# Four-layer transformer kernel: x1 transposed and split in the last turns of the first attention, first query projections issued within the indexer

## The chip, the cores and the metric

The kernel runs on one core of a Trainium2 chip. The metric is the device time of one execution in microseconds (us). The engines are named as the profile names them: PE is TensorE (matmul), PEld its weight loads, DVE VectorE, ACT ScalarE, POOL GpSimd, SP SyncE, which here only issues DMAs.

## What is computed

Four layers with residual adds and layer norms, on 8 sequences of 256 tokens (2048 rows of 512, so 16 tiles of 128 rows):

```python
x = layernorm(x + sparse_attention(x))   # latent attention, 32 heads, top-128 mask from an indexer
x = layernorm(x + gated_ffn(x))          # 4-bit weights, 1376 wide, silu(gate) * up, then down
x = layernorm(x + gqa_attention(x))      # 32 query heads on 8 key heads
x = layernorm(x + adapted_linear(x))     # W + lora_B lora_A, column norm, magnitude
```

The change touches the first two. `x1` below is the output of the first layer norm, which the gated FFN reads transposed and split into a high and a low part (float32 as a sum of two fp32r values), so that each product is made of two or three matmuls.

## The kernel before

All order is written out by hand: one program for each engine, in order, with semaphores between them. The stages are called one after the other in each program: `tensor_index`, `tensor_attention`, `tensor_ffn`, `tensor_gqa`, and the same for the other engines.

**Indexer.** For each of 8 sequences it projects keys and queries, makes index scores and a top-128 mask, and makes the latents (`qh0`, `ql0`, `q1s` for queries, `latk`, `kT` for keys). In the last sequence the weights of the first group of 4 heads are folded on the side: `tensor_fold_q` and `tensor_fold_o` (L367, L375) with their halves on ACT and DVE (`scalar_fold_*`, `vector_fold_*`); `fold_pe` (ACT L814, DVE L1133) comes at the very end. PSUM bank 0 (`MISC`) takes the folds. Every engine then waits in `index_done` (L251) for the last latents, scores and masks, since the next stage's buffers (`work`) lie on top of the indexer's.

**Attention.** 8 groups of heads (c) times 16 tiles (t), N = 128 turns. Turn i of the loop does `scores(i)`, the transposition of the probabilities of i-2, `q_project(i+3)` and `o_project(i-4)`, and at odd i the product with the values of i-3 and i-2. `q_project(u)` (L385) is ten matmuls into bank 1 + u % 3; three of them stand ahead of the loop. DVE follows with `rotate` (L1289 to L1291), ACT with `q_latent` (L884), POOL adds (L1671), and only then can `scores(0)` (L417) start. In the last group DVE adds each tile's output to `X` and takes its layer-norm statistics (`vector_layer_norm`, L1160 and L1179 to L1181), POOL makes the reciprocal root (L1646), and DVE normalises (L1328) one turn later. Five turns run after the last scores, to empty the pipeline. At its end every engine waits in `attention_done` (L268), which asks for all 16 normalised tiles:

```python
def attention_done(eng):
    eng.wait_ge(sem("oproj"), N)
    eng.wait_ge(sem("attn_normed"), NT)
    eng.wait_ge(sem("pT"), N)
    ...
```

**FFN.** Four quarters of 4 tiles, in each 11 steps of 128 columns of gate and up. Ahead of the first step four tiles of x1 are transposed (PE L517), copied as high part (ACT L931) and as low part (DVE L1369). In the first quarter the 4-bit weights are also unpacked, three units a step: `nibbles` (DVE L1376), `less_zeros` (DVE L1387), `whole` (ACT L939) or, for the down weights, `weight` (POOL L1701), `weight_hi` (ACT L935), `weight_lo` (POOL L1705). SP loads the packed units into a ring of three. `products` (PE L538, L539) makes 8 matmuls for gate or up in banks 0 to 3, which ACT (L950) and DVE (L1394) scale and sum; the products of the first step wait for all four tiles of x1.

Of the kernel before, what the change touches and what calls it, by code (L numbers as in the profile page):

```python
# [17 lines left out]
P = 128  # L18
# [54 lines left out]
def build_in(nc, ctx, a, out):  # L73
# [36 lines left out]
    qh0 = sb(attn, "qh0", [P, NT, P], F32R)  # L110
    ql0 = sb(attn, "ql0", [P, NT, P], F32R)
    q1s = sb(attn, "q1s", [P, NT, P], F32R)
    latk = sb(attn, "latk", [P, NT, P])
    kT = sb(attn, "kT", [P, NT, P])
# [11 lines left out]
    wt_pe = sb(attn, "wt_pe", [P, 2, HC * ROPE])  # L126

# [48 lines left out]
    d16 = [sb(ffn, f"d16{i}", [P, 512], F16) for i in range(3)]  # L176
    wtmp = sb(ffn, "wtmp", [P, D])
    cdiag = wtmp[:].rearrange("p (k n) -> p k n", k=KT)
    colnorm = sb(ffn, "colnorm", [P, D])
    nib = sb(ffn, "nib", [P, 512], U16)  # L180
    ints = sb(ffn, "ints", [P, 2, FM, KT, P], F32R)
    mag = sb(ffn, "mag", [P, KT])
    ccol = sb(ffn, "ccol", [P, KT])
    gs16 = sb(ffn, "gs16", [P, 2, FM, KT], F16)
    gs = sb(ffn, "gs", [P, 2, FM, KT])
    Wdh = sb(ffn, "Wdh", [P, FM, D], F32R)
    Wdl = sb(ffn, "Wdl", [P, FM, D], F32R)
    x1h = sb(ffn, "x1h", [P, KT, QUARTER], F32R)
    x1l = sb(ffn, "x1l", [P, KT, QUARTER], F32R)
# [78 lines left out]
    def attention_done(eng):  # L268
        eng.wait_ge(sem("oproj"), N)
        eng.wait_ge(sem("attn_normed"), NT)  # L270
        eng.wait_ge(sem("pT"), N)
        eng.wait_ge(sem("oT"), N // 2)
        eng.wait_ge(sem("prob"), N)

# [3 lines left out]

    def tensor_index():
# [100 lines left out]

    def tensor_attention():

        def q_project(u):  # L385
            p, hp = divmod(u, 2)
            c, b = divmod(p, B)
            w = c % 2
            if b == 0 and hp == 0:
                pe.wait_ge(sem("fold_q"), 2 * c + 2)  # L390
                pe.wait_ge(sem("fold_pe"), 2 * c + 2)
            if u >= 3:
                pe.wait_ge(sem("q_abs"), u - 2)
                pe.wait_ge(sem("q_turned"), u - 2)
            hi, lo, rest = (q[:, 2 * b:2 * b + 2, :].rearrange("p a n -> p (a n)") for q in (qh0, ql0, q1s))
            for h in (2 * hp, 2 * hp + 1):
                out_ = PS[:, QB + u % 3, h % 2 * S:(h % 2 + 1) * S]
                cols = slice(h * P, (h + 1) * P)
                pe.matmul(out_, Wh0[w][:, cols], hi, start=True, stop=False)
                pe.matmul(out_, Wl0[w][:, cols], hi, start=False, stop=False)  # L400
                pe.matmul(out_, Wh0[w][:, cols], lo, start=False, stop=False)
                pe.matmul(out_, Wh1[w][:, cols], rest, start=False, stop=False)
                m = pe.matmul(out_, Wl1[w][:, cols], rest, start=False, stop=True)  # L403
            m.then_inc(sem("qproj"), 1)
# [56 lines left out]
        for u in range(3):  # L461
            q_project(u)
        for i in range(N + 5):
# [3 lines left out]
            if c + 1 < NC:  # L467
                if t in (4, 6):
                    tensor_fold_q(c + 1, t // 6, misc_free)
                    misc_free = (sem("fold_q"), 2 * (c + 1) + t // 6 + 1)  # L470
                if t in (10, 12):
                    tensor_fold_o(c + 1, t // 12, misc_free)
                    misc_free = (sem("fold_o"), 2 * (c + 1) + t // 12 + 1)
            if 2 <= i < N + 2:
                p_transpose(i - 2)
            if i + 3 < N:
                q_project(i + 3)
# [9 lines left out]
        attention_done(pe)  # L487
# [21 lines left out]
    def tensor_ffn():  # L509

        def x1_transpose(t):
            if t >= 4 and t % 4 < 2:
                pe.wait_ge(sem("y_act"), 2 * (2 * FM * (t // 4) - 1) + t % 4 + 1)
            elif t >= 4:
                pe.wait_ge(sem("y_dve"), 2 * (2 * FM * (t // 4) - 1) + t % 4 - 1)
            for k in range(KT):
                m = pe.transpose(PS[:, YB + t % 4, k * P:(k + 1) * P], X[:, t, k * P:(k + 1) * P], ident[:])  # L517
            m.then_inc(sem("x1T_ps"), 1)

        def products(s, kind):  # L520
# [4 lines left out]
            for k in range(KT):  # L525
                if m == 0 and kind == 0:
# [11 lines left out]
                pe.matmul(PS[:, YB + k, :], ints[:, kind, m, k, :], x1h[:, k, :], start=True, stop=False)  # L538
                pe.matmul(PS[:, YB + k, :], ints[:, kind, m, k, :], x1l[:, k, :], start=False,  # L539
# [25 lines left out]
        for t in range(4):  # L565
            x1_transpose(t)
# [256 lines left out]
    def scalar_index():  # L823
# [26 lines left out]
        def folds(b, g):  # L850
            if b == B - 1 and g < 2:
                scalar_fold_q(0, g)
            elif b == B - 1:
# [20 lines left out]
        scalar_fold_pe(0)  # L874
        index_done(act)

    def scalar_attention():
# [29 lines left out]
        for i in range(N + 5):  # L907
            c, t = divmod(i, NT)
            if c + 1 < NC:
# [14 lines left out]
        attention_done(act)  # L924

    def scalar_ffn():

        def x1_transposed(t):
            act.wait_ge(sem("x1T_ps"), t + 1)
            bank = PS[:, YB + t % 4, :].rearrange("p (k n) -> p k n", k=KT)  # L930
            act.activation(x1h[:, :, (t % 4) * P:(t % 4 + 1) * P], bank, ACT.Copy).then_inc(sem("x1h"), 1)  # L931
# [4 lines left out]

        def whole(m, kind):
            act.wait_ge(sem("diff"), unit_at[(kind, m)] + 1)
            act.activation(ints[:, kind, m, :, :].rearrange("p k n -> p (k n)"), d16[kind][:],  # L939
                           ACT.Copy).then_inc(sem("ints"), 1)  # L940
# [35 lines left out]
        whole(0, 0)  # L976
        for t in range(4):
            x1_transposed(t)
        whole(0, 1)
        act.wait_ge(sem("unit_scales"), 1)  # L980
        for q in range(4):
            for m in range(FM):
                s = q * FM + m
                if q and m == 0:
                    for t in range(4 * q, 4 * q + 4):
                        x1_transposed(t)
# [7 lines left out]
                if q == 0 and m + 1 < FM:  # L994
                    whole(m + 1, 0)
                silu(s)
                if q == 0 and m + 1 < FM:
                    whole(m + 1, 1)
# [184 lines left out]
    def vector_index():  # L1183
# [56 lines left out]
        def folds(b, g):  # L1240
            if b == B - 1 and g < 2:
                vector_fold_q(0, g)
            elif b == B - 1:
# [33 lines left out]
        vector_fold_pe(0)  # L1277
        index_done(dve)

    def vector_attention():  # L1280
# [45 lines left out]
        def normalise(t):  # L1326
            dve.wait_ge(sem("ln_rstd"), t + 1)
            dve.tensor_scalar(X[:, t, :], X[:, t, :], mv[:, t % 4, 0:1], rstd[:, t % 4, :], ALU.subtract,  # L1328
                              ALU.mult).then_inc(sem("attn_normed"), 1)

# [3 lines left out]
        for i in range(N + 5):  # L1334
# [25 lines left out]
    order = [u for m in range(FM) for u in (m, FM + m, 2 * FM + m)]  # L1360
    unit_at = {divmod(u, FM): n for n, u in enumerate(order)}

    def vector_ffn():

        def x1_transposed(t):
            dve.wait_ge(sem("x1h"), t + 1)
            bank = PS[:, YB + t % 4, :].rearrange("p (k n) -> p k n", k=KT)
            cols = slice((t % 4) * P, (t % 4 + 1) * P)
            dve.tensor_tensor(x1l[:, :, cols], bank, x1h[:, :, cols].bitcast(F32), ALU.subtract).then_inc(sem("x1T"), 1)  # L1369

        def nibbles(n):
            i = n % RING
            dve.wait_ge(sem(f"unit{i}"), 32 * (n // RING + 1))
            if n >= 1:
                dve.wait_ge(sem("diff"), n)
            dve.tensor_scalar(nib[:], qpack[i], nib_par[:, 0:1], nib_par[:, 1:2], ALU.bitwise_and,  # L1376
                              ALU.logical_shift_right).then_inc(sem("nib"), 1)

        def less_zeros(n):
            (kind, m), i = divmod(order[n], FM), n % RING  # L1380
            dve.wait_ge(sem("nib"), n + 1)
            if m:
                if kind == 2:
                    dve.wait_ge(sem("weight"), m)
                else:
                    dve.wait_ge(sem("ints"), 2 * (m - 1) + kind + 1)
            dve.tensor_tensor(d16[kind][:], nib[:], zrep[i], ALU.subtract).then_inc(sem("diff"), 1)  # L1387
# [56 lines left out]
        for t in range(4):  # L1444
            x1_transposed(t)
        nibbles(2)
        less_zeros(2)
        for q in range(4):
            for m in range(FM):
                s = q * FM + m  # L1450
                unpack = q == 0 and m + 1 < FM
                if q and m == 0:
                    for t in range(4 * q, 4 * q + 4):
                        x1_transposed(t)
                scaled(s, 0, 2)
                if unpack:
                    nibbles(3 * m + 3)
                scaled(s, 0, 3)
                if unpack:
                    less_zeros(3 * m + 3)  # L1460
# [543 lines left out]
```

## Time and profile before

| what | value |
| --- | --- |
| median of 3 runs | 1847.69 us (1847.07 to 1848.2) |
| the profiled execution's own time | 1849.3 us |
| its span, first to last instruction | 1848.0 us |
| mean granted TensorE clock | 0.977 |
| busy: PE, PEld, DVE, ACT, POOL | 93%, 73%, 78%, 51%, 30% of the span |

### The profile page before, as it was taken

The numbers are of one execution on the slowest core, as the hardware profiler recorded it, in microseconds if no ns is written. First come the engines' busy times: TensorE is split into PE (matmuls) and PEld (weight loads), VectorE is DVE, ScalarE is ACT, GpSimd is POOL, SyncE is SP. The second block draws the span as 40 slices with busy tenths as digits, with TensorE's granted clock in tenths as the row PEclk, the third lists the DMA queues.
The fourth block names the chain that finished last, engine by engine and source line by source line (L and its number), as shares of the span: only waits on it lengthen the run. The fifth ranks groups of instructions, "written<-read, shape, count | busy, mean of one in ns | idle before, by whom it ended". The sixth has DMA issues, their size and how long they took to land.

```text
span 1848.0 us, 29044 instructions
## 1 busy us (share of the span) xinstructions
PE 1724.9 (93%) x9920; PEld 1344.0 (73%) x9920; DVE 1433.4 (78%) x3769; ACT 934.1 (51%) x2320; POOL 563.2 (30%) x441
## 2 busy tenths in 40 slices
PE   8999978999999999999997789999988999999986
PEld 7888867788888887888875566877765666666543
DVE  2888989888888788888897998788866766767753
ACT  2333325666666666666664665455534444444441
POOL 0000014444444444444554330111132212212222
PEclk9999988999999999999999999999997999999997
DMA  6000021101010101020000430010022221122200
GB/s 208 13 24 12 12 99 39 47 1 46 1 47 1 47 1 47 1 67 1 1 1 1 117 115 1 1 35 1 1 75 54 59 65 47 35 55 58 65 13 17
DMA packets 48157, 70.75 MB, mean 38 GB/s; under 512 B 7717, under 2 KB 28742, under 8 KB 48012
## 3 DMA queue, kind: packets, MB, share of 16 engines
q1 hardware_dynamic: 48012, 68.91, 12.9%
q8 instruction: 80, 1.31, 0.3%
q14 instruction: 65, 0.53, 0.1%
HBM read 45.26 MB, written 4.23 MB: 27 GB/s over the span
## 4 chain that ended last, share of the span: by engine, by line
PE 58%; DVE 19%; ACT 4%; issue 3%; POOL 1%; DVEq 0%; DMA 0%; ACTq 0%; POOLq 0%; SPq 0%
PE PS L417 9%; PE PS L440 4%; PE PS L429 4%; PE PS L455 3%; PE PS L700 3%; PE PS L456 3%; PE PS L457 3%; DVE gmax L1537 3%; PE PS L623 3%; PE PS L668 2%; PE PS L538 2%; PE PS L689 2%; DVE stat L1179 2%; PE PS L539 2%; DVE X L1160 2%
## 5 line engine op out<-in xcount | busy, mean ns | idle before, releaser
L1679 POOL TENSOR_TENSOR prob<-prob,rsum 128x512 f32<-128x512 f32 (+1 forms) x128 | 190.4, 1487 | 223.2 <-DVE rsum L1309 223.2
L892 ACT ACTIVATE prob<-prob,nmax 128x128 f32<-128x128 f32 (+1 forms) x512 | 225.2, 443 | 8.8 <-DVE nmax L1303 8.8
L1646 POOL TENSOR_TENSOR rstd<-stat,minus_half 128x1 f32<-128x1 f32 x64 | 37.4, 585 | 581.8 <-DVE stat L1181 581.8
L1671 POOL TENSOR_TENSOR qT<-r 64x512 f32<-64x512 f32 x128 | 162.8, 1272 | 156.4 <-DVE r L1291 155.1
L417 PE MATMUL PS<-kT,qT 128*128 128x128 f32 (+1 forms) x1024 | 197.5, 336 | 4.2 <-POOL qT L1671 2.6
L1068 ACT ACTIVATE gp<-PS 128x512 f32<-128x512 f32 x256 | 138.8, 596 | 107.8 <-PE PS L689 106.8
L417 PEld LDWEIGHTS PS<-kT,qT 128*128 128x128 f32 x1024 | 161.0, 193 | 44.0 <-issue 26.6
L1537 DVE TENSOR_REDUCE gmax<-PS 128x2 f32<-128x512 f32 x256 | 164.2, 683 | 29.6 <-PE PS L668 29.5
L899 ACT ACTIVATE pT<-PS 128x512 f32<-128x512 f32 (+1 forms) x128 | 104.1, 813 | 154.7 <-PE PS L429 153.8
L538 PE MATMUL PS<-x1h,ints 128*128 128x512 f32 x352 | 145.8, 414 | 21.8 <-ACT ints L939 13.2
L1303 DVE CUSTOM_DVE_ANT_0 prob<-PS,mask 128x128 f32<-128x128 f32 (+1 forms) x512 | 151.7, 353 | 17.5 <-PE PS L417 17.1
L539 PE MATMUL PS<-x1l,ints 128*128 128x512 f32 x352 | 140.7, 400 | 0.0
L1289 DVE TENSOR_TENSOR r<-PS,qrope 64x512 f32<-64x512 f32 x128 | 88.9, 695 | 54.2 <-PE PS L403 53.4
L299 PE MATMUL PS<-XT,wq_i 128*128 128x128 f32 x1024 | 118.4, 275 | 0.0
L299 PEld LDWEIGHTS PS<-XT,wq_i 128*128 128x128 f32 x1024 | 117.3, 192 | 0.7
L455 PE MATMUL PS<-Woh,oTh 128*128 128x512 f32 x256 | 103.3, 403 | 10.5 <-DVE oTl L1314 6.3
L429 PE MATMUL PS<-ident,prob 128*128 128x128 f32 x768 | 106.3, 275 | 3.4 <-POOL prob L1679 3.4
L884 ACT ACTIVATE qT<-PS 64x512 f32<-64x512 f32 x128 | 75.7, 591 | 63.3 <-PE PS L403 63.3
L538 PEld LDWEIGHTS PS<-x1h,ints 128*128 128x128 f32 x352 | 67.1, 191 | 55.6 <-ACT ints L939 21.0
L429 PEld LDWEIGHTS PS<-ident,prob 128*128 128x128 f32 x768 | 89.4, 142 | 22.5 <-issue 11.7
L668 PE MATMUL PS<-ks,qs 96*128 96x512 f32 x256 | 92.3, 435 | 12.2 <-DVE gmax L1537 11.2
L456 PE MATMUL PS<-Wol,oTh 128*128 128x512 f32 x256 | 101.3, 396 | 0.0
(198 smaller groups left out, 4336.4 us busy)
## 6 DMA issues: line engine op xcount, KB each, us to landing
wt_o<-in_o_w SPq DMA_DIRECT2D x8, 1024.0 KB, 8.7
qs<-qhi SPq DMA_DIRECT2D x64, 128.0 KB, 2.3
packed<-in_qpack SPq DMA_DIRECT2D x33, 128.0 KB, 2.4
packed<-zeros SPq DMA_DIRECT2D x33, 128.0 KB, 3.1
XT<-in_xT SPq DMA_DIRECT2D x8, 512.0 KB, 3.5
wq_i<-in_wq_i SPq DMA_DIRECT2D x4, 1024.0 KB, 9.2
wt_qn<-in_qnT SPq DMA_DIRECT2D x8, 512.0 KB, 3.5
X<-in_x SPq DMA_DIRECT2D x4, 1024.0 KB, 10.0
```

What stands on the lines that cost most here:

```text
L299: m = pe.matmul(PS[:, 1 + n % 2, h * P:(h + 1) * P], wq_i[:, k, (4 * g + h) * ID:(4 * g + h + 1) * ID], XT[b % 2][:, k, P:S], start=(k == ...
L417: m = pe.matmul(bank[:, h, 0:nk], qT[i // 2 % 2][:, h, j * P:(j + 1) * P], keys, start=True, stop=True)
L429: m = pe.transpose(PS[:, PTB + blk, s * P:(s + 1) * P], prob[i % 3][:, h, blk * P:(blk + 1) * P], ident[:])
L455: pe.matmul(PS[:, MISC, :], hi, Woh[w][:, q, :], start=(q == 0), stop=False)
L456: pe.matmul(PS[:, MISC, :], hi, Wol[w][:, q, :], start=False, stop=False)
L538: pe.matmul(PS[:, YB + k, :], ints[:, kind, m, k, :], x1h[:, k, :], start=True, stop=False)
L539: pe.matmul(PS[:, YB + k, :], ints[:, kind, m, k, :], x1l[:, k, :], start=False, stop=True).then_inc(sem("y"), 1)
L892: ins = act.activation(p, p, ACT.Exp, bias=nmax[i % 3][:, h:h + 1], scale=-1.0, accum_out=psum_[i % 3][:, h:h + 1])
L1303: ins = dve.tensor_tensor_reduce(prob[i % 3][:, h, 0:nk], bank[:, h, 0:nk], mask, -QSCALE, 3.0e38, ALU.add, ALU.min, nmax[i % 3][:, h:h + 1])
L1537: dve.tensor_reduce(gmax[t % 2][:, :, p2, g], PS[:, GS + a_, :].rearrange("p (h n) -> p h n", h=2), AX.X, ALU.max, negate=True).then_inc(s ...
L1671: pool.tensor_tensor(qT[p % 2][KVR:P, 2 * hp:2 * hp + 2, :], r1[u % 2][KVR:P], r2[u % 2][KVR:P], ALU.add).then_inc(sem("q_pe"), 1)
L1679: pool.tensor_tensor(p, p, rsum[i % 3][:].unsqueeze(2).broadcast_to([P, HC, nk]), ALU.mult).then_inc(sem("prob"), 1)
```

## The change

- At the indexer's end, `fold_pe` of the first group moves behind the second `fold_q` on ACT and DVE; `q_project` becomes `tensor_q_project`, and its first three calls are issued inside the indexer: two between the last index scores and the last `fold_o`, the third after the last latents are transposed.
- At the attention's end, `attention_done` goes away. The transposition of the first four tiles of x1, its two copies, the units 0 and 1 of the unpacking and the copy of the scales are issued in turns N to N+2 of the attention's loop, on other banks (1, 2, 3, 1). The first products wait for the last tile's add (`attn_added`) instead of its norm; the norms of the last two tiles move into the FFN's first step. SP waits for the end of group 7 only before it loads the scales.
- The move of `fold_pe` is the same on ACT and DVE.
- Buffers are placed in another order, and `ints` is laid out by step first, so that what is written early lies on nothing that is still read.

```diff
@@ def tensor_index
             for g in (2, 3):
                 head_scores(b, g)
+                if b == B - 1 and g == 3:
+                    tensor_q_project(0)
+                    tensor_q_project(1)
                 folds(b, g)
         latents_T(NT - 1)
+        tensor_q_project(2)
         index_done(pe)
@@ def tensor_q_project
+        if u == 2:
+            pe.wait_ge(sem("relu"), 8 * B - 3)
...
+    def x1_bank(t):
+        return YB + (1 + t % 3 if t < 4 else t % 4)
+
+    def x1_transpose(t):
+        if t == 0:
+            pe.wait_ge(sem("q_abs"), N)
+            pe.wait_ge(sem("q_turned"), N)
+        elif t == 3:
+            pe.wait_ge(sem("x1T"), 1)
+        elif t == 4:
+            pe.wait_ge(sem("attn_normed"), NT)
+        if t < 4:
+            pe.wait_ge(sem("attn_normed"), t + 1)
...
@@ def tensor_attention
-        for u in range(3):
-            q_project(u)
         for i in range(N + 5):
...
+            if i == N + 1:
+                x1_transpose(1)
             if 2 <= i < N + 2:
                 p_transpose(i - 2)
+            if i == N:
+                x1_transpose(0)
+            elif i == N + 2:
+                x1_transpose(2)
+                x1_transpose(3)
...
-        attention_done(pe)
@@ def products
+                if s == 0 and kind == 0 and k == 0:
+                    pe.wait_ge(sem("attn_added"), NT)
@@ def scalar_attention
+            if i == N + 1:
+                scalar_x1_transposed(1)
             if 2 <= i < N + 2:
                 p_transposed(i - 2)
+            if i == N:
+                scalar_x1_transposed(0)
+                scalar_whole(0, 0)
+            elif i == N + 1:
+                scalar_whole(0, 1)
+            elif i == N + 2:
+                scalar_x1_transposed(2)
+                scalar_x1_transposed(3)
@@ def vector_index
                 vector_fold_q(0, g)
+                if g:
+                    vector_fold_pe(0)
...
         latents_T(NT - 1)
-        vector_fold_pe(0)
@@ def vector_attention
             if 1 <= i <= N:
                 divide(i - 1)
             done = i - 5 - (NC - 1) * NT
-            if 0 <= done < NT:
-                normalise(done)
+            if i == N + 1:
+                vector_nibbles(1)
+                vector_less_zeros(1)
+            if 0 <= done < NT - 2:
+                vector_attn_normalise(done)
+            if i == N:
+                vector_nibbles(0)
+                vector_less_zeros(0)
+            elif i == N + 2:
+                vector_x1_transposed(2)
+                vector_x1_transposed(3)
             if i + 3 < N:
                 rotate(i + 3)
             if 4 <= i < N + 4:
                 o_project(i - 4)
+            if i == N:
+                vector_x1_transposed(0)
+                dve.wait_ge(sem("gs16"), 16)
+                dve.tensor_copy(gs[:], gs16[:]).then_inc(sem("unit_scales"), 1)
             if 2 <= i < N + 2 and i % 2:
                 attended(i // 2 - 1)
-        attention_done(dve)
+            if i == N + 1:
+                vector_x1_transposed(1)
@@ def vector_ffn
-        dve.wait_ge(sem("gs16"), 16)
-        dve.tensor_copy(gs[:], gs16[:]).then_inc(sem("unit_scales"), 1)
-        nibbles(0)
-        less_zeros(0)
-        nibbles(1)
-        less_zeros(1)
-        for t in range(4):
-            x1_transposed(t)
-        nibbles(2)
-        less_zeros(2)
+        vector_attn_normalise(NT - 2)
+        vector_nibbles(2)
+        vector_less_zeros(2)
...
                 if unpack:
                     less_zeros(3 * m + 3)
+                if s == 0:
+                    vector_attn_normalise(NT - 1)
@@ def gpsimd_ffn, weight
             if m:
                 pool.wait_ge(sem("weight_lo"), m)
+            else:
+                pool.wait_ge(sem("oproj"), N)
@@ def sync_ffn
-        attention_done(sync)
+        sync.wait_ge(sem("oproj"), (NC - 1) * NT)
         sync.dma_start(gs16[:], a["gs16"]).then_inc(sem("gs16"), 16)
...
+        sync.wait_ge(sem("oproj"), N)
         sync.dma_start(la[:], a["lora_A"]).then_inc(sem("lora"), 16)
```

## Rows read from the trace of the kernel before

**Rows 1.** The page, chain that ended last: share of the span by engine.

```profile
PE 58%; DVE 19%; ACT 4%; issue 3%; POOL 1%; DVEq 0%; DMA 0%; ACTq 0%; POOLq 0%; SPq 0%
```

**Rows 2.** Windows: stretch, busy us and instructions by engine, PE clock, DMA.

```profile
250.00:258.00 8.00, 4.50 (x20) 2.05 (x19) 7.28 (x24) 2.61 (x6) 0.69 (x1) 1.00 0.00 1
...
264.00:268.50 4.50, 4.30 (x20) 4.33 (x21) 1.71 (x4) 0.59 (x1) 0.00 (x0) 0.50 0.83 261
...
1019.90:1023.20 3.30, 3.26 (x8) 2.65 (x9) 0.96 (x3) 1.37 (x2) 1.15 (x1) 0.55 0.42 75
...
1040.00:1060.00 20.00, 16.07 (x68) 12.10 (x66) 19.75 (x37) 13.43 (x25) 5.92 (x4) 1.00 0.47 122
```

**Rows 3.** Timeline of PE where the indexer ends.

```profile
251.31 1.99 PE L312 MATMUL PS<-ikT,iqT 128*128 128x256 f32 x8
256.81 1.08 PE L379 MATMUL PS<-wt_o,wt_v 128*64 128x512 f32 x4 [3.50 <-DVE Wol L1126]
...
264.20 0.55 PE L399 MATMUL PS<-qh,Wh 128*128 128x256 f32 x1 [5.83 <-DVE Wl L1126]
```

**Rows 4.** Timeline of DVE, the last instructions of the indexer.

```profile
263.30 0.76 DVE L1126 TENSOR_TENSOR Wl<-wt_pe,Wh 128x256 fp32r<-128x256 f32 x2
```

**Rows 5.** The chain in order of time, into the attention: start, us, what.

```profile
266.81 0.69 DVE r L1289
...
271.14 1.27 POOL qT L1671
...
272.55 2.06 PE PS L417 x8
```

**Rows 6.** The chain in order of time, from the attention into the FFN.

```profile
1005.29 0.50 PE PS L455
...
1006.99 0.70 DVE X L1160
...
1010.15 0.61 DVE X L1160
...
1012.13 0.53 POOL rstd L1646
...
1013.29 1.64 DMA gs<-in_gs
1015.05 0.21 DVE gs L1439
...
1019.94 0.77 PE PS L538
...
1025.14 0.52 ACT ints L939
1025.68 1.28 ACT L955
```

**Rows 7.** Timeline of PE, last turns of the attention and transposition of x1.

```profile
997.60 0.50 PE L455 MATMUL PS<-Woh,oTh 128*128 128x512 f32 x1 [0.85 <-DVE oTl L1314]
...
1013.33 3.26 PE L517 MATMUL PS<-ident,X 128*128 128x128 f32 x16 [3.87 <-issue]
```

**Rows 8.** Groups of DVE, 996 to 1021 us: count, busy, mean ns, idle before.

```profile
L1328 DVE TENSOR_SCALAR X<-X,mv,rstd 128x512 f32<-128x512 f32 x5 | 2.7, 539 | 2.3 <-POOL rstd L1646 2.2
L1369 DVE TENSOR_TENSOR x1l<-PS,x1h 128x512 fp32r<-128x512 f32 x4 | 2.5, 682 | 0.3 <-ACT x1h L931 0.3
L1314 DVE TENSOR_TENSOR oTl<-PS,oTh 128x512 fp32r<-128x512 f32 x2 | 1.4, 686 | 0.2 <-ACT oTh L903 0.2
L1387 DVE TENSOR_TENSOR d<-nib,packed 128x512 f16<-128x512 uint16 x3 | 1.3, 425 | 0.1
L1376 DVE TENSOR_SCALAR nib<-packed,nib_par 128x512 uint16<-128x512 uint16 x3 | 1.2, 407 | 0.1
```

**Rows 9.** Timeline of DVE: tile 12's add, and an unpacking beside a busy POOL.

```profile
999.30 0.69 DVE L1160 TENSOR_TENSOR X<-X,PS 128x512 f32<-128x512 f32 x1 [1.24 <-PE PS L457]
...
1038.83 1.17 DVE L1387 TENSOR_TENSOR d<-nib,packed 128x512 f16<-128x512 uint16 x1
```

**Rows 10.** Timeline of POOL in the same two places.

```profile
997.71 2.11 POOL L1679 TENSOR_TENSOR prob<-prob,rsum 128x1024 f32<-128x1024 f32 x1 [0.37 <-DVE rsum L1309]
...
1038.55 1.16 POOL L1701 TENSOR_TENSOR wtmp<-d,packed 128x512 f32<-128x512 f16 x1 [0.46 <-POOL Wdl L1705]
```

More of the change, by code:

```diff
@@ L266, in held_free, with tensor_q_project @@
             eng.wait_ge(sem("down_part"), (FM - 1) * q + m + 1)
[L268 to L273, printed above, removed]
     def products_done(eng):
         eng.wait_ge(sem("y"), 8 * (LAST + 1))
+    order = [u for m in range(FM) for u in (m, FM + m, 2 * FM + m)]
+    unit_at = {divmod(u, FM): n for n, u in enumerate(order)}
+    def tensor_q_project(u):
+        p, hp = divmod(u, 2)
+        c, b = divmod(p, B)
+        w = c % 2
+        if b == 0 and hp == 0:
+            pe.wait_ge(sem("fold_q"), 2 * c + 2)
+            pe.wait_ge(sem("fold_pe"), 2 * c + 2)
+        if u == 2:
+            pe.wait_ge(sem("relu"), 8 * B - 3)
+        if u >= 3:
+            pe.wait_ge(sem("q_abs"), u - 2)
+            pe.wait_ge(sem("q_turned"), u - 2)
+        hi, lo, rest = (q[:, 2 * b:2 * b + 2, :].rearrange("p a n -> p (a n)") for q in (qh0, ql0, q1s))
+        for h in (2 * hp, 2 * hp + 1):
+            out_ = PS[:, QB + u % 3, h % 2 * S:(h % 2 + 1) * S]
+            cols = slice(h * P, (h + 1) * P)
+            pe.matmul(out_, Wh0[w][:, cols], hi, start=True, stop=False)
+            pe.matmul(out_, Wl0[w][:, cols], hi, start=False, stop=False)
+            pe.matmul(out_, Wh0[w][:, cols], lo, start=False, stop=False)
+            pe.matmul(out_, Wh1[w][:, cols], rest, start=False, stop=False)
+            m = pe.matmul(out_, Wl1[w][:, cols], rest, start=False, stop=True)
+        m.then_inc(sem("qproj"), 1)
     def tensor_index():
@@ L381, in tensor_fold_o @@
         m.then_inc(sem("fold_vo"), 1)
-    def tensor_attention():
[L385 to L404, printed above, removed]
+    def x1_bank(t):
[10 more added lines that the diff above has]
+            pe.wait_ge(sem("attn_normed"), t + 1)
+        elif t % 4 < 2:
+            pe.wait_ge(sem("y_act"), 2 * (2 * FM * (t // 4) - 1) + t % 4 + 1)
+        else:
+            pe.wait_ge(sem("y_dve"), 2 * (2 * FM * (t // 4) - 1) + t % 4 - 1)
+        for k in range(KT):
+            m = pe.transpose(PS[:, x1_bank(t), k * P:(k + 1) * P], X[:, t, k * P:(k + 1) * P], ident[:])
+        m.then_inc(sem("x1T_ps"), 1)
+    def tensor_attention():
         def scores(i):
@@ L509, in tensor_ffn @@
     def tensor_ffn():
[L511 to L518, printed above, removed]
         def products(s, kind):
@@ L873, in scalar_index, with scalar_x1_transposed, scalar_whole @@
         latents_T(NT - 1)
-        scalar_fold_pe(0)
         index_done(act)
+    def scalar_x1_transposed(t):
+        act.wait_ge(sem("x1T_ps"), t + 1)
+        bank = PS[:, x1_bank(t), :].rearrange("p (k n) -> p k n", k=KT)
+        act.activation(x1h[:, :, (t % 4) * P:(t % 4 + 1) * P], bank, ACT.Copy).then_inc(sem("x1h"), 1)
+    def scalar_whole(m, kind):
+        act.wait_ge(sem("diff"), unit_at[(kind, m)] + 1)
+        act.activation(ints[:, m, kind, :, :].rearrange("p k n -> p (k n)"), d16[kind][:],
+                       ACT.Copy).then_inc(sem("ints"), 1)
     def scalar_attention():
@@ L994, in scalar_ffn @@
                 if q == 0 and m + 1 < FM:
-                    whole(m + 1, 0)
+                    scalar_whole(m + 1, 0)
                 silu(s)
                 if q == 0 and m + 1 < FM:
-                    whole(m + 1, 1)
+                    scalar_whole(m + 1, 1)
                 if q == 0:
@@ L1276, in vector_index, with vector_x1_transposed, vector_nibbles, vector_less_zeros @@
         latents_T(NT - 1)
-        vector_fold_pe(0)
         index_done(dve)
+    def vector_x1_transposed(t):
+        dve.wait_ge(sem("x1h"), t + 1)
+        bank = PS[:, x1_bank(t), :].rearrange("p (k n) -> p k n", k=KT)
+        cols = slice((t % 4) * P, (t % 4 + 1) * P)
+        dve.tensor_tensor(x1l[:, :, cols], bank, x1h[:, :, cols].bitcast(F32), ALU.subtract).then_inc(sem("x1T"), 1)
+    def vector_nibbles(n):
+        i = n % RING
+        dve.wait_ge(sem(f"unit{i}"), 32 * (n // RING + 1))
+        if n >= 1:
+            dve.wait_ge(sem("diff"), n)
+        dve.tensor_scalar(nib[:], qpack[i], nib_par[:, 0:1], nib_par[:, 1:2], ALU.bitwise_and,
+                          ALU.logical_shift_right).then_inc(sem("nib"), 1)
+    def vector_less_zeros(n):
+        (kind, m), i = divmod(order[n], FM), n % RING
+        dve.wait_ge(sem("nib"), n + 1)
+        if m:
+            if kind == 2:
+                dve.wait_ge(sem("weight"), m)
+            else:
+                dve.wait_ge(sem("ints"), 2 * (m - 1) + kind + 1)
+        dve.tensor_tensor(d16[kind][:], nib[:], zrep[i], ALU.subtract).then_inc(sem("diff"), 1)
+    def vector_attn_normalise(t):
+        dve.wait_ge(sem("ln_rstd"), t + 1)
+        dve.tensor_scalar(X[:, t, :], X[:, t, :], mv[:, t % 4, 0:1], rstd[:, t % 4, :], ALU.subtract,
+                          ALU.mult).then_inc(sem("attn_normed"), 1)
     def vector_attention():
@@ L1463, in vector_ffn @@
                 if unpack:
-                    nibbles(3 * m + 4)
+                    vector_nibbles(3 * m + 4)
                 whole_sum(s, 0)
                 if unpack:
-                    less_zeros(3 * m + 4)
+                    vector_less_zeros(3 * m + 4)
                 scaled(s, 1, 2)
                 if unpack:
-                    nibbles(3 * m + 5)
+                    vector_nibbles(3 * m + 5)
                 scaled(s, 1, 3)
                 if unpack:
-                    less_zeros(3 * m + 5)
+                    vector_less_zeros(3 * m + 5)
                 if s:
```

80 lines of the change are left out of this document (20 added, 60 removed).

## The prediction

> **What bounds the kernel now.** I read the chain of waits on the page first. PE holds 58% of it and DVE 19% [rows 1], so a microsecond counts only where the chain runs through it, and the two places of the change have to be read one by one. For each I took the chain in order of time, then the timelines of PE, DVE and POOL around it.
>
> At the indexer's end PE is not the bound: between 250 and 258 us it is busy for 4.5 of 8 us, DVE for 7.28 [rows 2]. PE's last index scores start at 251.31; it then idles 3.5 us until DVE frees the fold bank, and 5.83 us more until DVE has written the last `fold_pe` half, at 264.06 [rows 3, 4]. Only then do the first query projections start, ten matmuls each at half clock (twenty take 4.3 us, clock 0.50 [rows 2]). DVE, which had been dense, idles until the first one is out and starts to rotate at 266.81. From there the chain is DVE, DVE, POOL at 271.14, first scores at 272.55 [rows 5].
>
> At the attention's end the chain goes PE output projection, DVE add and statistics, POOL root, DVE norm, tile after tile, to 1013.2 us. Then the barrier opens and everything that the FFN needs is serial: SP loads the scales (1.64 us plus the copy), DVE unpacks units, ACT and DVE split x1, and the first product starts at 1019.94 [rows 6]. Between the add of the last tile, at 1010.15, and that product lie 9.8 us, in which PE does nothing but sixteen transpositions [rows 6, 7].
>
> **First boundary, step by step.** `fold_pe` moves: DVE's 0.76 us [rows 4] is taken out at the end and put in behind the second `fold_q`. DVE is dense there, so all after it comes 0.76 later and the end stays at 264.06: worth nothing by itself. On ACT it falls into a stretch in which ACT is busy for a third of the time [rows 2]. Projections 0 and 1 are twenty matmuls: 4.3 us at half clock, about 2.2 to 2.4 at the full clock that stood there (1.00 in 250 to 258 [rows 2]). They go in at 253.2, when the scores are issued, and end by 255.6; PE's idle time until 256.81 hides them [rows 3]. Without that cover they would delay the last `fold_o` and with it the last latents, by up to 1.5 us at half clock. Projection 2 needs bank 3, which ACT has read by then, and falls into the 5.83 us of idle time. So when DVE passes `index_done` at 264.1 it rotates at once instead of at 266.81: 2.65 us gained. The rest of this chain (two rotations, POOL's add, the scores) keeps its length, since the first scores run at the low clock now and will again. The bounds: 0 if the following turns are paced by a colder PE (it now stands idle from about 261 to 270), 2.7 at most. I take 2.65, because DVE is what the chain shows from 266.81 on [rows 5]. SP's loads of X and of the next group's weights start at the same barrier as before, some 0.8 us later in time, and are used turns later.
>
> **Second boundary, step by step.** What goes away from the path is the norm of the last tile, the load of the scales, two units' unpacking, the split of x1 and the sixteen transpositions. What is left behind the last add is one wait. The question is how late the last add becomes, because DVE now does that work between the adds. PE's part is cheap: a tile's four transpositions are 0.8 us at 1.2 GHz (3.26 for sixteen [rows 7]), half of that at full clock, in gaps such as the 0.85 us ahead of 997.60 [rows 7] and the one ahead of 1005.29. ACT's copies fall into its idle time.
>
> DVE's list, from the add of tile 12, which started at 999.30 [rows 9]. A tile costs DVE 1.9 us from the start of its add to the end of its statistics (1010.15 to POOL's start at 1012.13 [rows 6], less the handover). So: tile 12, 1.9; low part of x1 tile 0, 0.68; scales, 0.21; unit 1, 0.41 + 0.43; norm 12, 0.54; tile 13, 1.9; `oTl`, 0.69; x1 tile 1, 0.68; norm 13, 0.54; x1 tiles 2 and 3, 1.36; sum 9.3, at most, since neighbours overlap by up to 0.07 each (a norm may instead wait for POOL's root, but 0.85 us of other work now lies in that gap) [rows 6, 8]. The add of tile 14 then starts at 1008.6 instead of 1006.99, and ends at 1009.3. It frees bank 0, so PE's last output projection follows, 1.70 us from PE's start to DVE's add (1005.29 to 1006.99 [rows 6]): last add 1011.0 to 1011.7, first product at about 1011.8. Against 1019.94 that is 8.1 us; with all overlaps counted, 8.9.
>
> The other bound is in unit 0: `nibbles` and `less_zeros` stand where DVE's idle time before 999.30 begins, at about 998.05 [rows 9], inside POOL's division of 997.71 to 999.82 [rows 10]. Free, they take 0.85 us and end before PE's result at 999.30: hidden by DVE's idle 1.24 us [rows 9]. But beside POOL's product at 1038.55 a `less_zeros` took 1.17 us instead of 0.43 and ended 0.3 after POOL did [rows 9, 10]. If that holds here, unit 0 ends at 1000.2 to 1000.4, the add of tile 12 starts 1.05 us late, and the gain is 7.1. POOL itself is not hurried by anything: its last division feeds `o_project(127)`, which has slack now. I take 7.9, between 7.1 and 8.9. The Trainium skill, SBUF — State Buffer, section "Who interferes with whom", says that such a DVE instruction with two SBUF inputs, or in a 2-port mode, is blocked for the whole POOL instruction if POOL came first. By that rule both parts of unit 0 would wait, the gain be 7.1 and the time 1837.9; the trace agrees for the 1.17 us row.
>
> Behind the first product nothing new is late. DVE has 1.2 us of the last statistics, the norm of tile 14 (0.54) and unit 2 (0.83) to do: 2.6 us, while six of the eight first matmuls, at the 0.41 of rows 2, need 2.5 us before DVE has anything to scale. The norm of tile 15 (0.54) delays the gate sum, but ACT then loads a table for 1.28 us ahead of its use [rows 6], which hides it. Units 3 and 4 are loaded earlier than needed. POOL's first `weight` waits for unit 2 as before. So the shift reaches the repeating steps of the first quarter unchanged, give or take 0.4 us.
>
> **The sum.** 2.65 + 7.9 = 10.55 us. The profiled execution (1849.3 by its own time, span 1848.0) would become 1838.7; it stood 1.6 above the median, so the median becomes 1847.69 - 10.55 = 1837.1.
>
> **The rivals.**
> - *The first gain is eaten.* PE enters the attention after a longer idle time and at half clock, and the first turns, which alternate between PE and DVE, are then paced by PE. For it: 264 to 268.5 ran at 0.50. Against: the chain there is DVE's. Loses 1.5 to 2.65: 1838.6 to 1839.8. Chance 0.13.
> - *DVE becomes the bound in the last turns.* Every inserted DVE piece waits for its partner (ACT's copy, POOL's root, POOL's port) instead of filling a gap, and the last add comes 2 to 5 us later than in my list. For it: the list has no idle time left in it. Gain of the second boundary 3 to 6, time 1839 to 1842. Chance 0.15.
> - *The split was hidden anyway.* If the first quarter were paced by loads and not by the start of the products, both gains would vanish there: 1847.7. Against: its chain has no DMA but the scales'. Chance 0.04.
> - *Slower.* The first quarter needs PE at full clock: 28 matmuls a step (16 of products, 12 of down) fill some 6.6 us of an 8 us step. With clock 1.00 it holds, busy 16 of 20 us [rows 2]. If the new start left PE at the low level in those steps, each would need 28 x 0.41 = 11.5 us, 3.5 us more; from the third such step on the kernel loses more than the 10.5 us that it gains, and with five it is at 1854. Against: 1023 onwards recovered at once after a longer pause. Chance 0.04.
> - *More than forecast*, if the products start at full clock and no port is blocked: 12 to 13, 1835. Chance 0.04. My forecast keeps 0.60.
>
> **How the numbers follow.** About 0.2%, 3.7 us, is what a measurement can tell from no change. Faster by more than that: 0.60 + 0.13 + 0.15 + 0.04 = 0.92, less 0.01 for a bad meeting of two rivals: 0.91. Within: 0.05. Slower: 0.04. The bounds of the forecast alone give 2.65 + 7.1 to 2.65 + 8.9, 1836.1 to 1837.9, with the 0.4 either way 1835.7 to 1838.3. The range for 8 in 10 takes in the first rival, most of the second and the better case: 1834.3 to 1841.3.
>
> **What the profile after would show.** First rotation of DVE at about 264.1 and first scores at about 269.9; PE's first twenty projection matmuls at 253 to 256. In the last turns, two microseconds and a half earlier than the times above: no idle time of DVE over 0.5 us between the add of tile 12 and that of tile 14; a long `less_zeros` if POOL's division blocks it; the first product 0.2 us after the last add, and 3.3 us of low clock or less. The prediction is wrong if first scores move by less than 1.5 us, if the last add comes later than 1010 us in the new time, or if the distance from the first product to the end, 828 us now, changes by more than 1 us.

## The result

The changed kernel takes 1838.47 us (median of 4 runs, 1837.21 to 1840.64) beside 1847.95 us for the kernel before. The ratio over all these runs is 0.9944, 95% interval 0.9932 to 0.9956: 10.3 us faster, with 8.1 and 12.6 as the ends (the two medians alone lie 9.5 us apart, since one of the four runs before took 1852.71). The forecast was 10.55.

**The profile after, first boundary.** Timeline of PE, to be held against [rows 3]:

```profile
252.23 0.47 PE L293 MATMUL PS<-qh,Wh 128*128 128x256 f32 x1
...
256.75 1.08 PE L402 MATMUL PS<-wt_o,wt_v 128*64 128x512 f32 x4 [1.80 <-DVE Wol L1150]
...
259.21 0.28 PE L297 MATMUL PS<-q1s,Wl 128*128 128x256 f32 x1
269.23 2.04 PE L440 MATMUL PS<-kT,qT 128*128 128x128 f32 x8 [9.73 <-POOL qT L1702]
```

Twenty projection matmuls fill 1.7 of the 3.5 us that PE stood idle ahead of the last fold, ten more end at 259.5, and then PE has nothing to do for 9.7 us. The chain in order of time, to be held against [rows 5]:

```profile
263.50 0.69 DVE r L1343
...
267.82 1.27 POOL qT L1702
269.09 0.14 issue
269.23 2.06 PE PS L440 x8
```

DVE goes from the last latents (its copy ends at 263.21) to its first rotation without waiting for PE. First scores come 3.32 us earlier, counted from the start of the span; 0.73 of that stood there already at 240 us, before anything that was changed, so the change itself brought 2.59.

**Second boundary.** Timeline of DVE, to be held against [rows 8, 9]:

```profile
994.75 1.99 DVE L1316 TENSOR_SCALAR nib<-packed,nib_par 128x512 uint16<-128x512 uint16 x1
996.77 0.43 DVE L1327 TENSOR_TENSOR d<-nib,packed 128x512 f16<-128x512 uint16 x1
997.12 0.68 DVE L1184 TENSOR_TENSOR X<-X,PS 128x512 f32<-128x512 f32 x1
...
1003.26 0.68 DVE L1309 TENSOR_TENSOR x1l<-PS,x1h 128x512 fp32r<-128x512 f32 x1
1003.86 0.54 DVE L1331 TENSOR_SCALAR X<-X,mv,rstd 128x512 f32<-128x512 f32 x1
1004.31 1.28 DVE L1309 TENSOR_TENSOR x1l<-PS,x1h 128x512 fp32r<-128x512 f32 x2
1005.51 0.67 DVE L1184 TENSOR_TENSOR X<-X,PS 128x512 f32<-128x512 f32 x1
...
1008.00 0.69 DVE L1184 TENSOR_TENSOR X<-X,PS 128x512 f32<-128x512 f32 x1 [0.61 <-PE PS L480]
```

DVE has no idle time worth naming from 994.3 to 1007.4: the pieces that lay behind the barrier now lie between the adds. `nibbles` of unit 0 takes 1.99 us instead of 0.41. POOL's line points at the cause, which an experiment below tests: its division runs from 994.48 to 996.59, and `nibbles` ends 0.15 us later. PE's lines show what DVE's list feeds:

```profile
994.48 2.11 POOL L1710 TENSOR_TENSOR prob<-prob,rsum 128x1024 f32<-128x1024 f32 x1 [0.37 <-DVE rsum L1363]
```

```profile
1006.33 0.47 PE L478 MATMUL PS<-Woh,oTh 128*128 128x512 f32 x1 [1.27 <-DVE X L1184]
...
1008.78 0.47 PE L558 MATMUL PS<-x1h,ints 128*128 128x512 f32 x1 [0.83 <-issue]
```

The first product starts 0.1 us behind the last add and at full clock (0.23 from one matmul to the next, where before it was 0.42 to 0.43), 11.16 us earlier than in [rows 6].

**Where it came from and where some of it went.** The span can be cut at points that all kernels have: ACT's copy of the 31st query block (start of the last sequence's second half), first scores (PE), the 62nd `oTh` copy (ACT, still in the repeating turns), first product (PE), last silu product (DVE, silu(gate) times up of the FFN's last step), last root (POOL). Lengths in us, one profiled execution each:

| kernel | start to copy | to first scores | to `oTh` 62 | to first product | to last silu product | to last root |
| --- | --- | --- | --- | --- | --- | --- |
| before | 240.01 | 32.54 | 715.16 | 32.23 | 332.65 | 492.22 |
| changed | 239.28 | 29.95 | 715.24 | 24.31 | 332.77 | 493.03 |
| foldpe_only | 241.49 | 32.58 | 712.67 | 32.31 | 332.90 | 492.44 |
| first_only | 241.27 | 29.97 | 713.52 | 32.17 | 333.46 | 492.19 |
| second_only | 240.98 | 32.55 | 712.86 | 24.33 | 332.89 | 492.96 |
| barrier_back | 239.03 | 29.97 | 715.16 | 27.36 | 333.90 | 493.28 |
| unit0_early | 239.94 | 29.96 | 715.24 | 23.71 | 332.87 | 493.58 |
| dve_twice | 241.74 | 29.96 | 715.36 | 25.86 | 333.70 | 490.59 |
| act_twice | 241.23 | 29.96 | 715.16 | 24.33 | 330.40 | 492.91 |
| pool_norms | 240.42 | 29.95 | 715.14 | 23.92 | 333.28 | 493.55 |
| before_warm | 239.65 | 33.27 | 713.02 | 32.22 | 333.64 | 493.17 |
| first_warm | 242.50 | 30.00 | 713.03 | 32.26 | 333.48 | 492.95 |
| after_warm | 240.85 | 29.98 | 713.04 | 24.31 | 331.91 | 492.56 |
| best_warm | 242.00 | 29.96 | 713.03 | 23.31 | 330.28 | 493.34 |

The second and the fourth length repeat to 0.15 us wherever the code is the same, so they can be read from one execution. The others move by 2 to 3.5 us between kernels that are alike there, which goes with timed intervals as wide as these. In the first two rows: 0.73 from the first column (not the change's), 2.59 and 7.92 from the two boundaries, 0.08 given back between them and 0.93 behind them, together 10.2, as the span has it (1848.0 to 1837.8).

### The profile page after: what moved, and what is told of

Its sections match the earlier page's. It is cut to its first block, busy times and chain, and to the rows that moved or that the text cites. A ratio compares the mean times of both kernels' runs of the same rounds, so it can differ in the third digit from the quotient of the medians.

```text
span 1837.8 us, 29035 instructions
## 1 busy us (share of the span) xinstructions
PE 1721.5 (94%) x9920; PEld 1340.6 (73%) x9920; DVE 1434.4 (78%) x3769; ACT 934.1 (51%) x2320; POOL 564.0 (31%) x441
## 4 chain that ended last, share of the span: by engine, by line
PE 61%; DVE 18%; ACT 3%; issue 3%; POOL 1%; DVEq 0%; ACTq 0%
PE PS L440 9%; PE PS L463 4%; PE PS L452 4%; PE PS L478 3%; PE PS L718 3%; PE PS L479 3%; PE PS L558 3%; PE PS L480 3%; DVE gmax L1568 3%; PE PS L559 3%; PE PS L641 3%; PE PS L686 2%; PE PS L707 2%; DVE stat L1203 2%; DVE X L1184 2%
```

## The experiments

All ratios are to the kernel before on the same chip.

**The two halves alone.** `first_only` is the kernel before with the first half, `second_only` the changed kernel without it.

> Kernel before with the first half of the change alone (fold_pe moved, three query projections within the indexer). Theory (each half shifts its own chain, and the shifts add): first scores 2.5 to 2.7 us earlier against the end of the indexer, and the same shift at the end of the kernel; total 0.13 to 0.15% faster, about 1845.3. Rival (the first half only looks good at the first scores and is eaten by PE at half clock in the next turns): total within 1 us of before. Rival (the halves help each other): under 1.5 us here, and the rest only with the second half.

> Changed kernel with the first half undone (fold_pe and the three projections back behind the indexer). Theory: first product 7.9 us nearer to the indexer's end than before, total 7.3 to 8.2 us faster than before, about 1840. Rival (the second half is worth less without the first): under 6 us.

Measured: first_only 0.9997 (0.9988 to 1.0006), 0.6 us, with ends of 1.1 us slower and 2.2 us faster, from 10 runs. second_only 0.9960 (0.9946 to 0.9974), 7.4 us (4.8 to 10.0). In the profiles each boundary is as short as in the changed kernel, 29.97 and 24.33 us, with the other untouched: as shifts of their own chain they add. But the time of first_only doesn't show its 2.6 us: its total fits the rival "eaten" better than the theory, and the interval leaves the 2.6 out by a little. From second_only to the changed kernel, which has the first half on top, the ratio falls from 0.9960 to 0.9944, 2.9 us, with intervals that overlap.

**fold_pe alone.**

```diff
                 vector_fold_q(0, g)
+                if g:
+                    vector_fold_pe(0)
...
-        vector_fold_pe(0)
```

> Kernel before with nothing but fold_pe moved behind the second fold_q on ACT and DVE. Theory (DVE is dense there, the 0.76 us is only moved): last latents 0.76 us later, DVE's last indexer instruction ends at the same time, first scores within 0.2 us of before. Rival (the fold at the end was itself the cost): first scores 0.7 us earlier.

Measured, in one run: 32.58 us to first scores, 32.54 before. The last latents come 0.67 us later, counted from the 31st query block. The timeline of DVE has them last, and then the same kind of wait for PE (2.92 us, 2.76 before):

```profile
265.12 0.29 DVE L1230 TENSOR_TENSOR q1s<-PS,qtmp 64x128 fp32r<-64x128 f32 x1
268.34 0.69 DVE L1291 TENSOR_TENSOR r<-PS,qrope 64x512 f32<-64x512 f32 x1 [2.92 <-PE PS L403]
```

So the move brings nothing by itself. It only lets PE start early; the 2.59 come once the projections use that.

**The barrier put back**, with the early split kept. The cut shows DVE's norms and PE's barrier; ACT, DVE and POOL get the same barrier, and the two norms leave the FFN's first step.

```diff
-            if 0 <= done < NT - 2:
+            if 0 <= done < NT:
                 vector_attn_normalise(done)
...
+        attention_done(pe)
         for q in range(4):
```

> Changed kernel, with all 16 norms in the attention's loop again and the barrier of before on PE, ACT, DVE and POOL at its end; transposition and split of x1 and units 0 and 1 stay in the last turns. Theory (most of the second gain is the serial work taken out of the gap, the barrier itself costs only the last root and norm): first product about 3 us later than in the changed kernel, total 7 to 8 us faster than before. Rival (the barrier was the main cost, the split was mostly covered): first product 5 us or more later, total at most 5 us faster than before.

Measured: first product 3.05 us later, as expected, but 0.9973 (0.9963 to 0.9983), 5.0 us faster than before (3.1 to 6.8), where 7 to 8 was expected: the interval leaves that out. The chain shows a second price:

```profile
1010.88 0.56 DVE X L1340
1011.43 0.09 issue
1011.52 0.77 PE PS L565
1012.29 0.43 PE PS L566
...
1016.56 0.44 PE PS L566
```

The windows around it: stretch, busy us by engine, and the granted clock, third number from the right.

```profile
1005.90:1011.40 5.50, 1.64 (x6) 1.05 (x6) 3.72 (x9) 0.00 (x0) 1.10 (x2) 0.89 0.00 0
1011.50:1017.00 5.50, 5.48 (x13) 4.39 (x14) 3.27 (x8) 2.07 (x3) 1.15 (x1) 0.50 0.34 72
```

PE had been busy for 1.64 of 5.5 us, fell to the lower clock, and the first step's matmuls then run at 0.43 us apiece with PE as the bound, 1.0 us more to the first silu product and 1.1 to the last. With it some 6.1 us would be left (10.3 - 3.05 - 1.1), which the interval takes in; the rest of the missing 2 us is not found in this profile.

**Unit 0 out of POOL's way.**

```diff
+            if i == N:
+                vector_nibbles(0)
+                vector_less_zeros(0)
             if 1 <= i <= N:
                 divide(i - 1)
```

> Changed kernel with unit 0 (nibbles, less_zeros) issued ahead of the reciprocal of the last turn instead of behind the norm of tile 11, so that it runs before POOL's last division instead of beside it. Theory (POOL's division holds the port and costs DVE 1.0 us of the way to the last add): nibbles back at 0.41 us, add of tile 12 and all after it 0.7 to 1.1 us earlier, total 0.05% faster than the changed kernel. Rival (the way to the last add runs over POOL's division and the product with the values, which this edit delays by 0.85): no change or up to 0.8 us slower. Rival (DVE's 1.99 us is not POOL's doing): nibbles still near 2 us.

Measured: 0.60 us less to the first product. `nibbles` is back at its own length:

```profile
994.90 0.40 DVE L1316 TENSOR_SCALAR nib<-packed,nib_par 128x512 uint16<-128x512 uint16 x1
995.34 0.43 DVE L1327 TENSOR_TENSOR d<-nib,packed 128x512 f16<-128x512 uint16 x1
```

The total, 0.9946 (0.9934 to 0.9958), can't tell 0.6 us from nothing. So the division beside it is what cost `nibbles` 1.6 us in the changed kernel; the expectation calls what the two engines share the port. Of the 1.6, 1.05 reached the add of tile 12: it starts 12.64 us behind the 62nd `oTh` copy, against 11.60 in the kernel before and in this one. But only 0.6 is to be had by this order, where 0.7 to 1.1 was expected all the way: the gain is 1.04 at the add of tile 12, 0.91 at that of tile 13, 0.62 at that of tile 14. The first rival was right in part. POOL's division now starts 0.78 us later, and PE and DVE wait for what comes of it:

```profile
998.09 1.09 PE L452 MATMUL PS<-ident,prob 128*128 128x128 f32 x8 [0.95 <-POOL prob L1710]
...
1002.71 0.69 DVE L1368 TENSOR_TENSOR oTl<-PS,oTh 128x512 fp32r<-128x512 f32 x1 [0.20 <-ACT oTh L932]
```

**Who sets the last add.** Two copies are written twice, on DVE or on ACT:

```diff
+        if t in (0, 1):
+            dve.tensor_tensor(x1l[:, :, cols], bank, x1h[:, :, cols].bitcast(F32), ALU.subtract).then_inc(sem("extra"), 1)
+            dve.wait_ge(sem("extra"), t + 1)
         dve.tensor_tensor(x1l[:, :, cols], bank, x1h[:, :, cols].bitcast(F32), ALU.subtract).then_inc(sem("x1T"), 1)
```

> Changed kernel in which DVE writes the low part of x1 twice for tiles 0 and 1, with a wait in between: some 0.7 us more each, 1.4 in all, same values. Theory (DVE's list between the adds sets the last add): first product 1.3 to 1.5 us later. Rival (PE's output projections with their waits set it, DVE has slack): 0.5 us or less.

> Changed kernel in which ACT writes the high part of x1 twice for tiles 0 and 2, with a wait in between: some 0.6 us more each, same values. Theory (ACT has room in the last turns): first product within 0.2 us of the changed kernel. Rival (the handover PE to ACT to DVE sets the pace): 0.5 to 1.2 us later.

Measured, in one run each: 1.55 us later with DVE's two (1.43 of it at the add of tile 14), 0.02 with ACT's two. DVE's list is the bound, at the full price of each piece; ACT's copies are free. The late start had a price behind it too, as in the kernel with the barrier: in dve_twice PE's clock fell 1.2 us ahead of the first product, and the first silu product came 1.0 us later still.

**DVE's norms on POOL**, tiles 12 to 15.

> Changed kernel with the norms of tiles 12 to 15 given to POOL, right behind its roots, instead of DVE. POOL takes 2.08 us for such a norm elsewhere, DVE 0.54. Theory (DVE's list sets the last add, POOL is idle): two norms less on DVE ahead of the last add, first product 0.9 us earlier, if POOL's norm does not hold up DVE's unpacking; gain in total 0.9 to 1.8 us. Rival (the port between the two is the price): unit 1 and unit 2 wait for POOL's norms, up to 1.7 us each, and the total is the same or up to 2 us slower.

Measured: first product 0.39 us earlier, where 0.9 was expected, 0.9935 (0.9917 to 0.9953), which overlaps the changed kernel's. Two norms, 0.9 us, left DVE's list, but half comes back ahead of the first product, where a `less_zeros` beside POOL's norm takes 0.88 instead of 0.43 us, and the rest in the first step: the first silu product is no earlier. POOL and DVE:

```profile
1000.89 2.14 POOL L1724 TENSOR_SCALAR X<-X,mv,rstd 128x512 f32<-128x512 f32 x1
...
1013.63 1.16 POOL L1737 TENSOR_TENSOR wtmp<-d,packed 128x512 f32<-128x512 f16 x1
```

```profile
1001.11 0.88 DVE L1327 TENSOR_TENSOR d<-nib,packed 128x512 f16<-128x512 uint16 x1
...
1013.62 1.33 DVE L1316 TENSOR_SCALAR nib<-packed,nib_par 128x512 uint16<-128x512 uint16 x1
```

The Trainium skill, SBUF — State Buffer, section "Who interferes with whom", says that of a POOL instruction and a DVE instruction that needs the ports they share, the one issued first holds them for its whole length while the other waits. The 1.99 us row fits that: it starts 0.27 us behind POOL's division and ends 0.15 us behind its end. The 1.33 us row ends 0.16 us behind POOL's product too, but the two start within 0.01 us, too close to tell their order. The 0.88 us row does not fit: it ends at 1001.99, 1.04 us before POOL's norm does, so it was held up for 0.45 us but not until POOL was done. No run here shows why.

**PE kept busy.** The third column of the table has two kinds of rows, some 713 and some 715.2 us, and the difference arises before the scores of turn 6, most of it in turns 4 and 5: from first scores to those of turn 4 it is 20.63 us in the kernel before and 20.00 in second_only, to those of turn 6 36.41 and 34.11. The windows over the 36.5 us from first scores, in the kernel before, the changed one and second_only:

```profile
272.50:309.00 36.50, 30.68 (x177) 26.31 (x177) 31.69 (x108) 18.29 (x60) 14.56 (x11) 0.82 0.27 100
```

```profile
269.20:305.70 36.50, 30.77 (x176) 26.45 (x176) 31.59 (x108) 18.29 (x60) 14.55 (x11) 0.82 0.36 134
```

```profile
273.50:310.00 36.50, 30.50 (x191) 26.26 (x192) 33.97 (x114) 18.91 (x61) 15.85 (x12) 0.91 0.27 99
```

At 0.82 the clock was at its lower level again in turns 2 and 3 (282.2 to 289.0 us in the kernel before) and once more in turns 4 and 5 (299.3 to 302.7). To test that, filler matmuls go where PE is idle, in the kernel before, in first_only, in the changed kernel and in a version with two reorderings (unit 0 early, tile 3's low part behind the statistics of tile 14). The cut is first_warm's:

```diff
+    def tensor_filler(count, bank):
+        for _ in range(count):
+            pe.matmul(PS[:, bank, 0:S], qh0[:, 0, :], qh0[:, 0:2, :].rearrange("p a n -> p (a n)"), start=True, stop=True)
...
         tensor_q_project(2)
+        pe.wait_ge(sem("relu"), 8 * B - 2)
+        tensor_filler(70, 4)
         index_done(pe)
...
+            if i < 4:
+                tensor_filler((8, 10, 24, 6)[i], MISC)
```

> Kernel before plus filler matmuls of 256 columns whose results nobody reads, only where PE stands idle: 44 ahead of the first query projections, 20 behind them, 64 in turns 0 to 4 of the attention. Theory (PE falls to half clock in the idle time around the first turns, and what the first turns lose by it depends on when it falls): from first scores to the scores of turn 6 some 34 us or less, as against 36.41 in the profile before, clock 1.00 there, the three projections in 3.6 us instead of 5.5; total 2 to 4 us faster than before. Rival (the length of the first turns is DVE's alone): 36.4 again, total within 1 us.

> The first half of the change alone, plus filler matmuls: 70 behind the third projection, 64 in turns 0 to 4. Theory (the first half brings 2.6 us of its own, which a colder PE gives back in many executions): with the clock held, first scores 0.7 to 2 us earlier against the indexer's end than in the kernel before with fillers, first turns as long as there, total 0.7 to 2 us faster than that kernel. Rival (the clock has no part in it, first_only's small gain is noise): same total as first_only, 1848.

> Changed kernel plus the same fillers as first_warm. Theory: first scores to the scores of turn 6 34 us or less instead of 36.5, no stretch at half clock between the indexer's end and turn 6, total 2 to 4 us faster than the changed kernel. Rival: the fillers get in the way, or the half clock cost nothing: total the same or slower.

> Changed kernel plus the fillers, plus unit 0 ahead of the last reciprocal, plus the low part of x1 tile 3 behind the statistics of tile 14. Theory: adds 0.6 us (unit 0, as measured alone) and 0.3 to 0.5 us (tile 3 moves into DVE's wait for the last output projection) to after_warm: first product 8.8 to 9.1 us nearer to the turn of the 62nd oTh copy than before, total 1 us faster than after_warm. Rival (something else on the way to the last add takes over, such as POOL's division): no faster than after_warm.

Measured: the clock is held, 1.00 over the same stretch (after_warm),

```profile
270.80:307.30 36.50, 34.23 (x256) 30.86 (x254) 33.77 (x114) 18.89 (x61) 15.89 (x12) 1.00 0.36 132
```

and likewise in the other three. All four kernels take 34.3 us from first scores to those of turn 6 and 713.0 us in the third column: in the profiles the 2.1 to 2.3 us go with the clock. But the totals hardly move: before_warm 0.9995 (0.9987 to 1.0004), first_warm 0.9991 (0.9983 to 1.0000), after_warm 0.9947 (0.9933 to 0.9960), best_warm 0.9940 (0.9928 to 0.9953). The 2 to 4 us that were expected of the fillers don't show, but 2 us could hide in these intervals. Two rows of the table point at reasons, and neither is tested: ahead of the first scores the fillers cost before_warm 0.7 us, and second_only and foldpe_only had 712.7 to 712.9 without fillers, so some executions have nothing to win. first_warm reaches first scores 3.27 us before before_warm does, where 0.7 to 2 was expected; 0.7 of that is again what the fillers cost there. best_warm's first product is 1.00 us nearer than the changed kernel's, as expected (0.60 from unit 0, 0.40 from tile 3), its time 11.1 us under the kernel before (8.7 to 13.3): the shortest second boundary, though by time alone it isn't distinct from the changed kernel.

## Why the prediction was right

- **What bounds.** Both boundaries were serial chains with PE idle, and both shrank as read. Nothing between them changed.
- **fold_pe is worth nothing by itself**: shown, 32.58 against 32.54.
- **First half, 2.65 us**: 2.59 at the first scores, and 2.54 to 2.59 in all ten kernels that have it, without or with fillers. That the timed total keeps it is not shown: first_only gained 0.6 us (-1.1 to 2.2), and six of the seven kernels with early projections and no fillers had the long first turns (715.2), against one of three without. If that is more than chance, it is the rival "the first gain is eaten" in another form, by a clock that falls again in turns 2 to 5 rather than by the first scores. With three executions on one side it stays open how much of the 2.6 us an average execution loses. With the clock held, first_warm's median is 0.95 us under before_warm's, with intervals that overlap.
- **Second half, 7.9 us**: 7.92 to the first product, and 7.92 still at the first silu product. That the value was hit to 0.02 is luck. The prediction took 7.9 between two bounds, 7.1 (no overlaps, unit 0 held up) and 8.9 (all overlaps, unit 0 free), and gave no working for the value between. What the run shows is one part of each, all overlaps and unit 0 held up (8.9 less 1.05 is 7.85). Unit 0 was held up in full, 1.05 us at the add of tile 12, just as the bound had it. The list from that add to the add of tile 14 took 8.39 us (997.12 to 1005.51), where the sum had 9.3 at most, since each piece starts up to 0.09 us before the row of the one before ends. It was `nibbles` that was held up, not `less_zeros`, of which the prediction expected the long row; the length lost is the same. That DVE's list sets the last add is shown by dve_twice and act_twice.
- **Behind the first product** the forecast was a shift that stays, give or take 0.4 us. The first products ran at full clock, but the first silu product lies 11.70 us behind the first of them as it did before (11.71): in that step PE now waits for DVE and ACT (0.66 us ahead of 1013.23). From the first to the second silu product it took 8.82 us instead of 8.27, and 0.55 us were lost. PE had stood idle for 3.00 us ahead of the third step, its clock fell, and the step began at the lower level:

```profile
1023.55 0.80 PE L558 MATMUL PS<-x1h,ints 128*128 128x512 f32 x1 [3.00 <-ACT ints L903]
```

```profile
1024.00:1032.00 8.00, 7.65 (x28) 5.81 (x27) 7.16 (x13) 4.30 (x9) 2.94 (x2) 0.84 0.36 103
```

All nine kernels with the second half have a low stretch of 3.4 us there. In six of them the clock falls 2.7 to 3.3 us behind the first silu product, and the step takes 8.8 us; in three (act_twice, after_warm, best_warm) it falls 3.6 to 4.5 us behind it, and the step takes 7.97. The five kernels without the second half take 8.27 to 8.34, whether the clock falls there or not. So an execution with the second half can lose 0.55 us here or gain 0.3, and what decides between them is not shown.

In the profiled execution the loss had shrunk to 0.1 us by the last silu product, and another 0.8 was lost by the last root, which kernels with the same code there differ by too. The prediction called itself wrong if the distance from first product to end changed by more than 1 us. It changed by 0.93 (828.06 to 828.99), just inside, but the sign could not have told much: the five kernels with the old second half have 828.1 to 830.0 there.
- **The rivals.** "DVE becomes the bound in the last turns" had the mechanism right, since DVE has no idle time left, but not its price. "Slower" by a cold PE happened in one step and not in each: 0.55 us in the third step, and 1.0 in the first step of barrier_back and dve_twice. "More than forecast" got one of its two conditions, products at full clock, and nothing came of it.

## What to carry to other kernels

At a boundary between stages, price the serial work in the gap piece by piece, then price it again where it goes: here DVE, with no idle time left, charged each moved piece in full, and ACT, with idle time, nothing. Look at what its neighbour on the shared port does at that moment, for an unpacking beside a POOL product took 1.99 us instead of 0.41; another order cured that, but gave back only 0.6 us, since POOL's own product then came later and others waited for it. Where 2 us are at stake in 1840, read lengths between points that all versions share, since the rest of the kernel moves by more than that from run to run.

## What the runs showed of the hardware

- A DVE `tensor_scalar` on 16-bit data beside a running POOL instruction took 1.99 us (changed kernel), 1.33 or 0.60 us (pool_norms) instead of 0.41, and ended 0.15 to 0.16 us behind POOL each time. A `tensor_tensor` on 16-bit data took 1.17 us (kernel before) or 0.88 us (pool_norms) instead of 0.43; the first ended 0.29 us behind POOL, the second 1.04 us ahead of POOL's end.
- PE fell to the lower clock behind idle stretches: after 1.64 us of work in 5.5 us the next 5.5 us ran at 0.50 (barrier_back), while in the changed kernel gaps of 0.83, 1.27 and 1.35 us between short bursts left it at 1.00, and a gap of 3.00 us, ahead of 1023.55, did not. In the attention's first turns the same code ran at 0.82, 0.91, 0.93 or 0.95 on average over 36.5 us. It took 36.4 us to the scores of turn 6 at 0.82, but 34.1 at 0.91 (second_only) and 34.8 at 0.93 (first_only): where the low stretches fall counts, and not only their sum.
- The first 240 us, the same code in all fourteen kernels, took 239.0 to 242.5 us.
